# Graph network, second layer: 96 wide normalised rows are gathered, and the pooled half is made per edge

**Profiler page.** How to read it: one execution, slowest core, us unless ns; L and a number is a source line. 1 busy time by engine, 2 the same in 40 slices (tenths; PEclk the granted TensorE clock), 3 DMA queues, 4 the chain that set the end, 5 groups by cost and what they waited for, 6 DMA issues and landing times. The chain is left out here.

```text
span 2364.9 us, 43959 instructions
## 1 busy us (share of the span) xinstructions
PE 1545.5 (65%) x8119; PEld 1147.3 (49%) x8119; DVE 1708.9 (72%) x6985; ACT 592.3 (25%) x1718; POOL 1701.0 (72%) x1794
## 2 busy tenths in 40 slices
PE   5566666666666666665776676666666666666675
PEld 4333433343343443343446666655566655566542
DVE  8777777777777777777657776777777777777767
ACT  5222222222222222222462212212221222212213
POOL 6777777777777777776457777777777777777733
PEclk8778888888888888887778888898888899988986
DMA  5333333333333333333034444444444444444421
GB/s 177 91 91 90 92 91 91 92 89 92 91 90 92 92 89 92 91 90 78 28 100 120 118 119 117 119 118 119 118 117 119 118 119 117 117 120 118 116 73 60
DMA packets 214454, 240.60 MB, mean 102 GB/s; under 512 B 97210, under 2 KB 165562, under 8 KB 214426
## 3 DMA queue, kind: packets, MB, share of 16 engines
q0 software_dynamic: 79872, 164.11, 28.0%
q1 hardware_dynamic: 134182, 76.07, 11.8%
q10 hardware_dynamic: 372, 0.12, 0.0%
HBM read 226.85 MB, written 13.26 MB: 102 GB/s over the span
## 5 line engine op out<-in xcount | busy, mean ns | idle before, releaser
L495 POOL DMA_INDIRECT rows<-table,indices x832 | 801.6, 964 | 258.6 <-issue 255.8
L543 POOL DMA_INDIRECT rows<-table,indices x832 | 793.2, 953 | 267.4 <-issue 243.3
L762 PE MATMUL ps<-onehot,msg 128*97 128x128 f32 x1664 | 290.4, 329 | 392.4 <-DVE sum_feat L1018 389.4
L762 PEld LDWEIGHTS ps<-onehot,msg 128*97 128x97 f32 x1664 | 234.4, 197 | 551.4 <-DVE sum_feat L1018 529.8
L668 ACT ACTIVATE ends<-ps,is_end 128x96 f32<-128x96 f32 x832 | 215.6, 342 | 829.8 <-PE ps L846 826.4
L752 PE MATMUL ps<-w_edge,stream 128*128 128x384 f32 x832 | 412.7, 633 | 0.0
L1106 DVE TENSOR_TENSOR_SCAN scanned<-stream,ps 96x512 f32<-96x512 f32 x208 | 252.8, 1215 | 198.3 <-PE ps L838 195.7
L990 DVE TENSOR_TENSOR pre<-rows,ps 128x768 f32<-128x768 f32 x208 | 198.5, 954 | 234.1 <-DMA rows<-table,indices 231.5
L838 PE MATMUL ps<-ident,rows 128*96 128x128 f32 x832 | 147.6, 305 | 278.5 <-DMA rows<-table,indices 277.7
L1085 DVE TENSOR_SCALAR onehot<-columns,dst_rel 128x128 f32<-128x128 f32 x832 | 248.8, 299 | 97.5 <-PE ps L854 91.9
L1009 DVE TENSOR_SCALAR onehot<-columns,dst_rel,gate 128x128 f32<-128x128 f32 x832 | 285.9, 344 | 31.7 <-DVE gate L999 16.3
(11 more groups left out here) (112 smaller groups left out, 1211.1 us busy)
## 6 DMA issues: line engine op xcount, KB each, us to landing
stream<-same_dst SPq DMA_DIRECT2D x208, 192.0 KB
rows<-table,indices POOLq DMA_INDIRECT x1664
stream<-in_edge_attr_t SPq DMA_DIRECT2D x208, 64.0 KB, 2.1
indices<-in_src_lanes SPq DMA_DIRECT2D x416, 2.0 KB, 1.7
table<-rows SPq DMA_DIRECT2D x13, 386.0 KB, 3.4
table<-pre SPq DMA_DIRECT2D x13, 384.0 KB, 2.5
stream<-inv_degree SPq DMA_DIRECT2D x13, 192.0 KB, 2.8
out<-x_nodes SPq DMA_DIRECT2D x13, 192.0 KB, 1.9
```

The lines of the kernel that those rows point to most:

```text
L495: nc.gpsimd.indirect_dma_start(rows[:, slot, j * ROW0:(j + 1) * ROW0], None, table0[:, :], bass.IndirectOffsetOnAxis(ap=indices[:, slot, j ...
L543: nc.gpsimd.indirect_dma_start(rows[:, slot, j * ROW1:(j + 1) * ROW1], None, table1[:, :], bass.IndirectOffsetOnAxis(ap=indices[:, slot, j ...
L762: last = nc.tensor.matmul(ps[0:D + 1, 4 + slot % 2, j * P:(j + 1) * P], msg[:, slot % 2, j, :], onehot[:, slot % 2, j, :], start=True, sto ...
```

**Timings so far.**

| what | value |
| --- | --- |
| time, median of 3 runs | 2356.19 us (2355.14 to 2358.79) |
| span of the profiled execution | 2364.9 us |
| busy over the span | PE 65%, DVE 72%, ACT 25%, POOL 72% |
| gathers of `edges0` / `edges1` on POOL | 832 x 964 ns / 832 x 953 ns |
| landing of one table store (386 KB) | 3.4 us |
| 96x512 matmul in `update` (L778), full clock / half clock | 1.02 us / 1.91 us for the pair of records |
| ACT copy of 96x512 from PSUM in `update` (L643) | 0.58 us |
| POOL memset 128x128 (L445) / 128x4 (L444) | 0.21 us / 0.10 us |
| POOL's first wait in the first stage, for DVE | from 1.98 us to 5.42 us |

**Reference program.**

```python
h = jnp.maximum(_layernorm(x, axis=-1), 0.0)
x = x + L0(h, ...)                         # gated messages, summed per destination
h = jnp.maximum(_layernorm(x, axis=-1), 0.0)
x = x + L1(h, ...)

def L1(x, src, dst):                       # x is h above
    agg_sum = segment_sum(x[src], dst)
    h_mean = agg_sum / maximum(deg, 1.0)[:, None]
    out1 = batch_norm(x @ W_self1 + h_mean @ W_neigh1)
    hp = relu(x @ W_pool + b_pool)
    h_max = segment_max(hp[src], dst)
    out2 = batch_norm(x @ W_self2 + h_max @ W_neigh2)
    return leaky_relu(out1 + out2)
```

**Modification.** The second table has 96 floats per row: only the normalised rows. `update` no longer turns them, no longer makes the pooled half, and no longer keeps the turned rows in `h_feat`; ScalarE writes the normalised rows into `h_nodes`, and they are stored from there. The index loads of the first four groups of `edges1` are issued ahead of these stores. In `edges1` TensorE turns the gathered rows, ScalarE copies them to SBUF, TensorE multiplies them by `w_pool` (one 96x512 product per group), and the scan reads that product. (The relu is the scan's, which starts at zero and takes the maximum.) The self part, turning a node tile and multiplying it by `w_self`, is done for one tile of 128 nodes in every fourth iteration of `edges1`, instead of in 13 matmuls of 512 columns between `update` and `edges1`. The clearing of `max_feat` moves from DVE, ahead of `update`, to POOL, ahead of the first stage, and ACT no longer waits for `ones_made`.

```diff
-ROW1 = 2 * D + 1
+ROW1 = D + 1
-        table1 = nc.dram_tensor("table1", (NPAD, ROW1), F32)
+        table1 = nc.dram_tensor("table1", (NPAD, D), F32)
...
+            for slot in range(RING):                                   # SyncE
+                sp.wait_ge(gathered[slot], 64 * (NG // RING))
+                sp.dma_start(indices[:, slot, :], src_lanes[:, slot * GROUP:(slot + 1) * GROUP])\
+                  .then_inc(index1_loaded[slot], 16)
+            for c in range(NCH):
+                sp.wait_ge(update_h_rows, c + 1)
+                sp.dma_start(tile_rows(table1)[:, c * 4:c * 4 + 4, :], h_nodes[:, c * 4:c * 4 + 4, :])\
+                  .then_inc(update_stored, 16)
...
+                if slot == 0:                                          # SyncE, load1
+                    wait(sp, node_turned, turn)
+                    sp.dma_start(h_tile[:, 0, 0, :], h_nodes[:, bass.ds(turn, 1), :].rearrange("p a f -> p (a f)"))\
+                      .then_inc(node_staged, 16)
...
+            nc.gpsimd.memset(max_feat[:, :], 0.0).then_inc(maxima_zero, 1)   # POOL, start
...
-                        rows[:, slot, j * ROW1:(j + 1) * ROW1], None, table1[:, :],
+                        rows1[:, slot, j * ROW1:j * ROW1 + D], None, table1[:, :],
...
-            act.wait_ge(ones_made, GROUP)                              # ScalarE
...
+                if (c := step.item(0)):                                # ScalarE, edges1
+                    at, slot, turn = c
+                    wait(act, turned, at + 1)
+                    wait(act, pooled, at - 1)
+                    nc.scalar.activation(h_chunk[0:D, slot % 2, :], ps[0:D, 0, :], ACT.Copy).then_inc(turned_kept, 1)
...
-                if (c := step.item(5)):                                # TensorE, update
-                    at, slot, turn = c
-                    wait(pe, update_h_rows, at + 1)
...
-                if (c := step.item(5)):
-                    at, slot, turn = c
-                    wait(pe, update_copied, at + 1)
...
-                        last = nc.tensor.matmul(ps[:, 6 + slot % 2, j * D:(j + 1) * D], h_chunk[:, slot % 2, j * P:(j + 1) * P],
-                                                w_pool[:, :], start=True, stop=True)
...
+                if (c := step.item(0)):                                # TensorE, edges1, first
+                    at, slot, turn = c
+                    wait(pe, gathered1[slot], (turn + 1) * 64)
+                    wait(pe, turned_kept, at)
...
+                    for j in range(GROUP):
+                        last = nc.tensor.transpose(ps[0:D, 0, j * P:(j + 1) * P],
+                                                   rows1[:, slot, j * ROW1:j * ROW1 + D], ident[:, :])
+                    last.then_inc(turned, 1)
...
+                    wait(pe, turned_kept, at + 1)                      # after picked(at - 2)
                     wait(pe, scan_done, at - 1)
+                    nc.tensor.matmul(ps[0:D, 1 + slot % 2, :], w_pool[:, :], h_chunk[:, slot % 2, :],
+                                     start=True, stop=True).then_inc(pooled, 1)
...
-                    wait(dve, turned, at + 1)                          # VectorE, edges1
+                    wait(dve, pooled, at + 1)
```

More of the change, by code:

```diff
@@ L40 @@
 NG = ET // GROUP
+assert NG == 4 * NT and NCH * 4 == NT
 RING = 4
 ROW0 = 2 * D
-ROW1 = 2 * D + 1
+ROW1 = D + 1
 BN_EPS = LN_EPS = 1e-5
@@ L116, in gnn @@
         self_feat = sb("self_feat", [P, NPAD])
-        h_nodes = self_feat[:, 0:NT * D].rearrange("p (t f) -> p t f", f=D)
+        h_nodes = self_feat[:, NPAD - NT * D:NPAD].rearrange("p (t f) -> p t f", f=D)
         h_feat = sb("h_feat", [D + 1, NPAD])
@@ L120, in gnn @@
         max_feat = sb("max_feat", [D, NPAD])
-        rows = sb("rows", [P, RING, GROUP * ROW1])
+        rows = sb("rows", [P, RING, GROUP * ROW0])
         indices = sb("indices", [P, RING, GROUP], I32)
@@ L140, in gnn @@
         y_tile = sb("y_tile", [P, 2, 4, D])
-        out_rows = rows
+        rows1 = rows[:, :, 0:GROUP * ROW1]
         mean_chunk, scaled1, summed_parts = u_chunk, u_chunk, h_chunk
@@ L264, in gnn @@
         update_h_rows = sem("update_h_rows")
[L265 to L270, removed]
+        update_stored = sem("update_stored")
+        node_staged = sem("node_staged")
+        node_turned = sem("node_turned")
+        node_kept = sem("node_kept")
         self_product = sem("self_product")
@@ L278, in gnn @@
         turned = sem("turned")
+        turned_kept = sem("turned_kept")
+        pooled = sem("pooled")
         scan_done = sem("scan_done")
@@ L387, in _ @@
                     sp.dma_start(to, of).then_inc(node_weights_loaded, 16)
-            def store1(step):
-                if (c := step.item(5)):
-                    at, slot, turn = c
[L393 to L397, removed]
+            for slot in range(RING):
[6 more added lines that the diff above has]
+                  .then_inc(update_stored, 16)
             sp.wait_ge(same_stored, 16)
             sp.wait_ge(pre_product, NG)
-            for slot in range(RING):
-                sp.wait_ge(gathered[slot], 64 * (NG // RING))
             def load1(step):
                 at, slot, turn = step.item()
-                wait(sp, gathered1[slot], turn * 64)
-                sp.dma_start(indices[:, slot, :], src_lanes[:, bass.ds(at * GROUP, GROUP)])\
-                  .then_inc(index1_loaded[slot], 16)
+                if not (isinstance(at, int) and at < RING):
+                    wait(sp, gathered1[slot], turn * 64)
+                    sp.dma_start(indices[:, slot, :], src_lanes[:, bass.ds(at * GROUP, GROUP)])\
+                      .then_inc(index1_loaded[slot], 16)
                 wait(sp, scan_done, at - RING + 1)
@@ L530, in update @@
                       .then_inc(update_rstd, 1)
-            walk(pool, NCH, 5, RING, 2 * RING, update)
-            for slot in range(RING):
-                pool.wait_ge(update_stored[slot], 16 * -(-(NCH - slot) // RING))
+            walk(pool, NCH, 3, RING, 2 * RING, update)
+            pool.wait_ge(update_stored, 16 * NCH)
             def gather1(step):
@@ L632, in update @@
                     wait(act, update_nmr2, at + 1)
-                    wait(act, update_stored[slot], turn * 16)
                     for j in range(4):
-                        last = nc.scalar.activation(out_rows[:, slot, j * ROW1:j * ROW1 + D],
+                        last = nc.scalar.activation(h_nodes[:, bass.ds(at * 4 + j, 1), :].rearrange("p a f -> p (a f)"),
                                                     x_nodes[:, bass.ds(at * 4 + j, 1), :]
@@ L639, in update, with edges1 @@
                     last.then_inc(update_h_rows, 1)
-                if (c := step.item(5)):
+            walk(act, NCH, 4, RING, 2 * RING, update)
+            def edges1(step):
+                if (c := step.item(0)):
                     at, slot, turn = c
[L642 to L645, removed]
-                    at, slot, turn = c
[L647 to L662, removed]
+                    wait(act, turned, at + 1)
+                    wait(act, pooled, at - 1)
+                    nc.scalar.activation(h_chunk[0:D, slot % 2, :], ps[0:D, 0, :], ACT.Copy).then_inc(turned_kept, 1)
                 if (c := step.item(1)):
@@ L667, in edges1 @@
                     for j in range(GROUP):
-                        last = nc.scalar.activation(ends[:, slot % 2, j, :], ps[:, 2 + slot % 2, j * D:(j + 1) * D],
+                        last = nc.scalar.activation(ends[:, slot % 2, j, :], ps[:, 3, j * D:(j + 1) * D],
                                                     ACT.Copy, scale=is_end[:, bass.ds(at * GROUP + j, 1)])
                     last.then_inc(ends_done, 1)
+                if (c := step.item(0)) and c[1] == 1:
+                    at, slot, turn = c
+                    wait(act, node_turned, turn + 1)
+                    nc.scalar.activation(h_feat[0:D, bass.ds(turn * P, P)], ps[0:D, 0, 0:P], ACT.Copy)\
+                      .then_inc(node_kept, 1)
+                if (c := step.item(0)) and c[1] == 3:
+                    at, slot, turn = c
+                    wait(act, self_product, turn + 1)
+                    nc.scalar.activation(self_feat[0:D, bass.ds(turn * P, P)], ps[0:D, 0, 0:P], ACT.Copy)\
+                      .then_inc(self_kept, 1)
             walk_edges(act, 1, edges1)
@@ L800, in update, with edges1 @@
                     last.then_inc(update_product, 1)
-                if (c := step.item(5)):
-                    at, slot, turn = c
-                    wait(pe, update_copied, at + 1)
-                    wait(pe, update_evac, at - 1)
-                    for j in range(4):
-                        last = nc.tensor.matmul(ps[:, 6 + slot % 2, j * D:(j + 1) * D], h_chunk[:, slot % 2, j * P:(j + 1) * P],
-                                                w_pool[:, :], start=True, stop=True)
[L808 to L824, removed]
```

(48 more changed lines are left out.)

**Predicted.** The prediction took POOL's gather issue to bound the second edge stage, leaving its length unchanged, with the gain in the update stage: 5.6 + 4 + 8 - 2.5 - 1.5 = about 14 us less, so 2342 us, range 2328 to 2359.

**After the run.** The edit saved 0.76% of the run time.

The changed kernel takes 2340.47 us (median of 4 runs, 2339.6 to 2341.01); the kernel before took 2357.49 us in the same measurement (2355.14 to 2359.35). That is 17.0 us less, a ratio of 0.9924 with the 95% interval 0.991 to 0.9937. The forecast was 2342 us, 14 us less. The two profiled executions, 2364.9 us before and 2338.7 us after, lie 26.2 us apart, 9 us more than the timed medians: in every run of this case in which both are known the time is 1.8 to 2.0 us above the span, so the profiled execution of before was a long one (no timed one of that kernel was above 2366 us), and its rows give places better than amounts.

A forecast was written before the change was run, and what follows sets the result against it.

The forecast's parts named there:

- Second edge stage bound by GpSimd's issue: Second edge stage: GpSimd issues gathers back to back, 5.01 us per group of four; other engines have slack, so its length stays.
- the rival, TensorE falling behind: Second edge stage: half-clock TensorE makes the period 5.2 us, not 5.01; 40 us lost, 2382 us; chance of slower 0.12.
- Fewer bytes per row are worth nothing: Gathers of the second edge stage: assumed that fewer bytes per row do not shorten an issue; no gain counted.
- Clearing off the path, 5.6 us: Update stage: the 5.61 us clearing of max_feat on DVE stands ahead of everything, with ACT after it; 5.6 us less.
- Steady period of 4.82 us untouched, only half-clock stretches help, 4 us: Update stage: removed work is not on the 4.82 us chunk loop; only periods stretched by half-clock PE shorten, about 4 us.
- Earlier first gather, 8 us: End of update stage: without pooled tail, with indices loaded ahead and a 3.4 us store, the next gather starts 8 us earlier.
- Clearing on GpSimd pushes the start back, 2.5 us: Kernel start: POOL's clearing of max_feat, some 6 us, pushes its first work about 2.5 us back.
- A longer last chain, 1.5 us: End of second edge stage: the last group's longer chain adds 1.5 us.

**Why the prediction was right, and which steps were off.**

**The main cause.** The gain of 17.0 us (2357.49 to 2340.47 us) comes in the main from the update stage between the two edge stages, in which GpSimd issues no gathers, and to a smaller part from the narrower rows. Three pieces were undone, each alone. With the clearing of max_feat back on VectorE, and ScalarE waiting behind it, the kernel took 5.25 us more than the changed kernel. With the turning, copying and pooled product back in the stage, and the store of the table waiting for them, it took 7.8 us more. With 192 floats per row it took 3.7 us more than a kernel with 96 on the same chip, 5.7 us by the distances to the kernel before, with up to 0.8 us of it for a doubled store. Together 16.8 to 18.8 us, against 15.9 and 17.0 in the two comparisons with the kernel before; that the pieces add up so closely is in part chance, since the last two have some us of clock and spread in them. In the traces the stretch from the last gather of the first edge stage to the first of the second went from 113.53 to 91.97 us; the profiled execution of before was a long one, so this overstates it.

**Second edge stage bound by GpSimd's issue: right.** The gathers stayed back to back at 1.25 us each, and the stage took 1042 us after 1045.5. TensorE had room: 3.75 us busy of 5.0 per group where 4.4 was forecast. The forecast added the new product at full clock and left the old work at the clock it had had; in fact the granted clock rose from 0.89 to 1.00. The one-hot products of the sums took 315 ns per record before and 273 ns after, for the same work. So the rival, TensorE falling behind and 40 us lost, was far off. The higher clock stood in all seven traces with the new product, the one with wide rows too, so it is not the width that brought it. In the update stage, which lost work, the granted clock fell from 0.78 (1138 to 1210 us) to 0.63; over five traces without that work it was 0.50 to 0.68, and with the work put back it was 0.83 in both. The Trainium skill, page TensorE: Matmul & The Clock Gate, section Part 1, says that the gate is set "based on how busy the PE has been recently"; by that rule, the trace agrees: the edge stage with more work has the higher clock, and the update stage with less work the lower one.

**Fewer bytes per row are worth nothing: probably off, the size is open.** The forecast took 953 and 964 ns, both at about 770 bytes per row, as no evidence of a dependence, and set it to zero. With 192 floats per row again a gather took 955 ns, against 947 to 951 in six traces with 96, and the stage 1046.84 us against 1040.6 to 1043.4. But in the same execution the gathers of the first edge stage, whose rows never changed, took 966 ns against 960 to 963. Taken against that stage 1 to 2 us remain for the width; the timed medians say 3 to 5 us. The Trainium skill, page DMA: Bandwidth & Descriptors, section SWDGE vs HWDGE vs iDMA, says that for DMAs from GpSimd a core of that engine computes the descriptors in software. That fits an issue which depends on the 128 rows and hardly on their bytes; where the few ns come from no run here shows.

**Clearing off the path, 5.6 us: right.** 5.25 us timed, 6.2 in the trace of its undoing.

**Steady period of 4.82 us untouched, only half-clock stretches help, 4 us: the mechanism right, the size a matter of the clock.** The changed kernel kept the period at 4.8 us (a loop of 64.9 us in two traces), and with the removed work put back the later periods were 4.87 and 4.82 us too. At half clock it is TensorE that sets the period, with its work for a chunk back to back: 7.63 us in the kernel before, 5.07 us without the removed work. So the removal is worth some 2.6 us for every chunk that meets TensorE at half clock and nothing for the others. How many do differs between traces: the loop of the kernel before was 71.3 us, with the work back it was 67.1 us twice, and a kernel with none of the work had 67.5 us when TensorE sat at half clock for the whole stage. The 4 us lie between the 6.4 and the 2.2 us seen; by the timed medians, putting the work back without making the store wait cost 4.5 us, of which the trace has 2.1 us ahead of the work.

**Earlier first gather, 8 us: right in size, one of its reasons not.** The distance from the last rstd to the first gather fell from 15.14 to 5.90 us. With the work back and the store waiting it was 13.04 us, so the pooled tail is 7.1 us of it. The early index loads, which the forecast counted among the causes, are worth 0.1 us: put back behind the stores they landed as late as the store itself. The remaining 2 us lie between the issue of the last store and the first gather, 5.2 us before and 3.1 after. They fit a smaller store, 2.1 us to landing instead of 3.4 at the median, which was not tried alone.

**Clearing on GpSimd pushes the start back, 2.5 us: wrong on the path.** GpSimd's first work did move, from 5.42 to 7.64 us. Yet the first gather came at 55.84 us against 57.15 before; two executions of the changed kernel had it at 55.84 and 58.76 us, and 55.10 us was seen with the clearing on VectorE. GpSimd used to wait 7.9 us for VectorE's statistics in that stage, and in the two traces of the changed kernel 0.9 and 3.5 us: the slack took most of the delay. About 1 us is left of the 2.5, by the timed 5.25 us against 6.2 in the trace, and it is not told apart from nothing.

**A longer last chain, 1.5 us:** from the last gather to the end 94.7 us before, 95.3 to 97.2 us in the seven traces after. It fits, and isn't told apart from chance.

**The sum.** It gave 14 us, and 17.0 and 15.9 were measured. The start-up cost that did not come, the width and the exit (9.2 us by the traces instead of 8) all miss towards a larger gain, and each is of the size of the spread between executions. So the forecast was near since its large terms were right, and the last 2 to 3 us can't be divided among the small ones.

**What to carry to other kernels.**

Where an engine with a fixed issue time sets the pace of the long stages, look for the stretches in which it issues nothing: here 113 us between two gather stages gave most of the gain, and the work moved from there into a stage with idle engines did not lengthen it (1042 us after 1045.5). Price a stage by the loop that sets its period, not by the busy time taken out of it, and a start-up delay by how long the delayed engine used to wait there. Work that was added to TensorE here came with a higher granted clock (0.89 to 1.00), and work taken away with a lower one (0.78 to 0.63), so busy times from before do not add up. And before a few us are read from one trace, look how a stage that no edit touched moved in the same trace.

**What the runs showed of the hardware that was not expected.**

- The granted clock of TensorE in the second edge stage went from 0.89 to 1.00 with one more 96x512 product per group of 5 us, and busy time rose by only 0.37 us per group (674.69 us before, 748.41 after, in 1000 us, some 199 groups).
- In the update stage, whose length TensorE does not set at full clock, the granted clock was 0.83 in both traces with the turning and the pooled product put back, and 0.50 to 0.68 in the five without them.
- At half clock TensorE sets the period of a chunk in that stage: 7.63 us with this work and 5.07 us without it, against 4.82 at full clock.
- A gather of 128 rows took 953 and 955 ns to issue with some 770 bytes per row and 947 to 951 ns with 384; the same gathers with 768 bytes in the first edge stage took 960 to 966 ns, so halving the bytes changes the issue by 1% at most.
- The first gather of the first edge stage came at 55.84 and 58.76 us in two executions of one kernel. In the second GpSimd waited 3.5 us for VectorE's statistics where it had waited 0.9; why, no run here shows.
